# Four gathered tables of a graph kernel with their rows ordered by partition first and tile second

**Profile.** How to read it: one execution, slowest core, us unless ns; L and a number is a source line. 1 busy time by engine, 2 the same in 40 slices (tenths; PEclk the granted TensorE clock), 3 DMA queues, 4 the chain that set the end, 5 groups by cost and what they waited for, 6 DMA issues and landing times.

```text
span 4553.1 us, 97683 instructions
## 1 busy us (share of the span) xinstructions
PE 2868.8 (63%) x9778; PEld 2034.1 (45%) x9778; DVE 2409.9 (53%) x7855; ACT 1652.2 (36%) x6665; POOL 3133.8 (69%) x3310
## 2 busy tenths in 40 slices
PE   5566666666636666666667666666667666666665
PEld 4455555555524444444444444444444344444444
DVE  6577777777654444444465444444446444444444
ACT  3244444444423333333355333333333333333332
POOL 3777777777447777777742777777772677777775
PEclk9667776777655555555588555555558655555555
DMA  4544444444232222222214222222224322222222
GB/s 139 135 130 129 129 130 130 130 128 129 61 60 55 56 55 55 55 55 55 55 71 177 55 55 55 55 55 55 55 54 156 114 55 55 55 55 55 55 55 68
DMA packets 210001, 373.35 MB, mean 82 GB/s; under 512 B 68219, under 2 KB 130429, under 8 KB 209454
## 3 DMA queue, kind: packets, MB, share of 16 engines
q0 software_dynamic: 114432, 262.84, 22.9%
q1 hardware_dynamic: 95022, 105.57, 7.8%
HBM read 301.27 MB, written 66.89 MB: 81 GB/s over the span
## 4 chain that ended last, share of the span: by engine, by line
PE 29%; DMA 28%; issue 21%; POOL 11%; DVE 7%; DVEq 2%; ACT 1%; POOLq 1%; SPq 1%; ACTq 0%
DMA span<-t_d,idx 24%; PE ps L1349 20%; POOL span L935 8%; PE ps L1375 2%; DMA span<-qv_d,idx 2%; POOL rows L935 2%; PE ps L1376 2%; DVE onehot L541 1%; PE ps L1290 1%; PE ps L1248 1%; DVE SUMS L665 1%; PE ps L1314 1%; DVEq L434 1%; POOL span L923 1%; DVE work L672 1%
## 5 line engine op out<-in xcount | busy, mean ns | idle before, releaser
L923 POOL DMA_INDIRECT span<-t_d,idx x2310 | 2182.5, 945 | 858.6 <-PE ps L1349 453.5
L1349 PE MATMUL ps<-span,onehot 128*128 128x128 f32 (+1 forms) x4704 | 1798.5, 489 | 1157.4 <-issue 644.9
L1349 PEld LDWEIGHTS ps<-span,onehot 128*128 128x128 f32 x4704 | 1173.6, 311 | 1783.3 <-issue 1073.1
L1032 ACT ACTIVATE rows<-span 128x128 f32 (+1 forms) x2352 | 729.9, 310 | 1984.8 <-DMA span<-t_d,idx 1937.7
L715 DVE TENSOR_TENSOR SUMS<-SUMS,ps 128x128 f32 (+1 forms) x2352 | 680.4, 289 | 1325.0 <-PE ps L1349 1312.5
L541 DVE TENSOR_SCALAR onehot<-iota_row,col 128x128 f32<-128x128 f32 x2352 | 752.0, 320 | 335.8 <-PE ps L1349 318.0
L935 POOL DMA_INDIRECT span<-qv_d,idx x672 | 665.1, 990 | 209.5 <-issue 194.7
L1248 PE MATMUL ps<-big,work 128*128 x1664 | 341.1, 368 | 270.6 <-DVE work L585 268.9
L1248 PEld LDWEIGHTS ps<-big,work 128*128 128x128 f32 x1664 | 292.0, 264 | 319.7 <-issue 319.7
L1016 ACT ACTIVATE idx<-col 128x1 int32 (+1 forms) x2310 | 429.1, 187 | 3.0 <-issue 0.8
L1041 ACT ACTIVATE onehot<-iota_row,near 128x128 f32<-128x128 f32 x832 | 284.9, 392 | 307.1 <-PE ps L1290 299.8
(11 more groups left out here) (200 smaller groups left out, 1691.2 us busy)
## 6 DMA issues: line engine op xcount, KB each, us to landing
span<-t_d SPq DMA_DIRECT2D x3584, 0.5 KB
t_d<-rows SPq DMA_DIRECT2D x98, 512.0 KB, 2.6
span<-t_d,idx POOLq DMA_INDIRECT x2310
span<-t_d SPq DMA_DIRECT2D x1792, 0.5 KB
work<-near_d SPq DMA_DIRECT2D x208, 128.0 KB, 3.2
span<-qv_d,idx POOLq DMA_INDIRECT x672, 2.9
qv_d<-rows SPq DMA_DIRECT2D x49, 128.0 KB, 1.7
rows<-qv_d,idx POOLq DMA_INDIRECT x160, 2.8
```

The source lines that it names most:

```text
L923: g.indirect_dma_start(ring[:, k % RING, 0:width], None, table, bass.IndirectOffsetOnAxis(ap=idx[:, k % RING:k % RING + 1], axis=0)).then_ ...
L1032: a.activation(where[:, bass.ds(at, 1), 0:width], rows_in.rearrange("p (a f) -> p a f", a=1), ACT.Copy).then_inc(done, 1)
L1349: t.matmul(ps[k % RING][:, 0:width], onehot[:, k % RING, :], rows_in, start=True, stop=True).then_inc(g["summed"], 1)
```

**Timings so far.**

- time, median of 3: 4559.54 us (4555.45 to 4560.89)
- profiled execution: time, span: 4555.16 us, 4553.1 us
- GpSimd busy: 69%
- TensorE busy (matmul): 63%
- VectorE busy: 53%
- ScalarE busy: 36%
- gathers of layers 1 to 3 (L923): 2310, mean 945 ns on GpSimd
- gathers of layer 0 (L935): 832, mean about 0.99 us on GpSimd
- granted TensorE clock, mean: 0.594
- store of a tile of layer 2's or 3's table: 512 KB, 2.6 us to landing
- store of a tile of layer 0's table: 128 KB, 1.7 us to landing
- DMA traffic: 373.35 MB, mean 82 GB/s

**Task.**

```python
edge_index = jnp.stack([src, dst])
h = jnp.maximum(_layernorm(x, axis=-1), 0.0)
x = x + _L0_gnn_ref(h, Wq, Wk, Wv, Wscale, src, dst)     # softmax(q[src]*k[dst]) over dst, times v[src]
h = jnp.maximum(_layernorm(x, axis=-1), 0.0)
x = x + _L1_gnn_ref(h, edge_index, edge_weight, W1_w, W1_b)
#   norm = deg_inv[src] * deg_inv[dst]; sum over dst of norm * (h[src] + h[src]*h[dst] @ W1.T + b1)
h = jnp.maximum(_layernorm(x, axis=-1), 0.0)
x = x + _L2_gnn_ref(h, weight, gate_weight, edge_weight1, src, dst, edge_type_8)
#   table row (src, rel) = (h[src] @ W2[rel]) * sigmoid(h[src] @ gate[rel])
h = jnp.maximum(_layernorm(x, axis=-1), 0.0)
x = x + _L3_gnn_ref(h, L3_gnn_W, edge_type_8, src, dst)  # table row (src, rel) = h[src] @ W3[rel]
```

**Modification.** Node n = 128 t + p had table row n; it now has row 49 p + t. The tables of layers 0, 2 and 3 are still stored one tile at a time, the pieces of the 128 partitions now 49 rows apart; a part of layer 1's table (13 or 10 tiles) is now one contiguous run in each partition. The row numbers are computed once at the start on VectorE, for all layers; the indices that SyncE reads for its edge tiles all come from one table with the new numbers, twice as large as the table of codes was.

```diff
--- before.py
+++ after.py
@@ -185,7 +185,7 @@
 
         win_d = dram("win_d", (EDGE_TILES + 1,), I32)
         tile_d = dram("tile_d", (2, EXTRA), I32)
-        code_d = dram("code_d", (EDGE_TILES * P,), I32)
+        code_d = dram("code_d", (EDGE_TILES, 2 * P), I32)
         rows_d = dram("rows_d", (EDGE_TILES, 4 * P))
         key_d = dram("key_d", (SCORES * P + 2,))
         near_d = dram("near_d", (SCORES * P,), BF16)
@@ -439,11 +439,14 @@
             v.wait_ge(s_edges, 12 * 16)
             link(v.tensor_scalar(ends[:], RI[:, :, 0, P - 1], 7, None, ALU.arith_shift_right))
             link(v.tensor_scalar(ends[:], ends[:], float(NODE_TILES - 1), None, ALU.min), "ends")
-            link(v.tensor_copy(R[:, :, 0:2, :], RI[:, :, 0:2, :]))
-            link(v.scalar_tensor_tensor(R[:, :, 2, :], RI[:, :, 1, :], float(RELS), RI[:, :, 2, :],
+            link(v.tensor_copy(R[:, :, 0, :], RI[:, :, 0, :]))
+            link(v.tensor_scalar(RI[:, :, 0, :], RI[:, :, 1, :], 7, None, ALU.arith_shift_right))
+            link(v.tensor_scalar(R[:, :, 1, :], RI[:, :, 1, :], float(NODE_TILES), None, ALU.mult))
+            link(v.scalar_tensor_tensor(R[:, :, 1, :], RI[:, :, 0, :], 1.0 - float(P * NODE_TILES), R[:, :, 1, :],
+                                        ALU.mult, ALU.add))
+            link(v.scalar_tensor_tensor(R[:, :, 2, :], R[:, :, 1, :], float(RELS), RI[:, :, 2, :],
                                         ALU.mult, ALU.add), "rows")
-            link(v.scalar_tensor_tensor(RI[:, :, 2, :], RI[:, :, 1, :], float(RELS), RI[:, :, 2, :],
-                                        ALU.mult, ALU.add), "code")
+            link(v.tensor_copy(RI[:, :, 1:3, :], R[:, :, 1:3, :]), "code")
 
             link(v.tensor_copy(endsf, ends[:]))
             link(v.tensor_tensor(lower, endsf.unsqueeze(1).to_broadcast([P, EXTRA, CHUNKS]),
@@ -1430,8 +1433,9 @@
             sp.dma_start(key_d[SCORES * P + 1:SCORES * P + 2].rearrange("(a b) -> a b", a=1), minus1[:, 1:2]).then_inc(s_key, 16)
 
             sp.wait_ge(dve_step, mark["code"])
-            sp.dma_start(code_d[0:nfull * P].rearrange("(c p i) -> p c i", p=P, i=P), RI[:, 0:CHUNKS - 1, 2, :]).then_inc(s_code, 16)
-            sp.dma_start(code_d[nfull * P:EDGE_TILES * P].rearrange("(p i) -> p i", i=P), RI[0:CTAIL, CHUNKS - 1, 2, :]).then_inc(s_code, 16)
+            sp.dma_start(code_d[0:nfull, :].rearrange("(c p) f -> p c f", p=P),
+                         RI[:, 0:CHUNKS - 1, 1:3].rearrange("p c k i -> p c (k i)")).then_inc(s_code, 16)
+            sp.dma_start(code_d[nfull:EDGE_TILES, :], RI[0:CTAIL, CHUNKS - 1, 1:3].rearrange("p k i -> p (k i)")).then_inc(s_code, 16)
             sp.wait_ge(dve_step, mark["kept"])
             for j in range(2):
                 sp.dma_start(tile_d[j].rearrange("(p a) -> p a", a=1), few[0:EXTRA, j:j + 1]).then_inc(s_scratch, 16)
@@ -1449,10 +1453,10 @@
                 def body(s, k, r):
                     for w in waits:
                         sp.wait_ge(w, s + 1)
-                    sp.dma_start(table[bass.ds(s * P, P), :], staged_rows[:, k, :]).then_inc(d["stored"][k], 16)
+                    sp.dma_start(table[:, bass.ds(s, 1), :].rearrange("p a f -> p (a f)"), staged_rows[:, k, :]).then_inc(d["stored"][k], 16)
                 staged(sp, NODE_TILES, TILES, [(0, body)])
 
-            store(d0, qv_d, qv_out, [d0["qv"]])
+            store(d0, qv_d.rearrange("(p t) f -> p t f", p=P), qv_out, [d0["qv"]])
 
             sp.wait_ge(s_key, 16 * 6)
             sp.wait_ge(d0["k"], NODE_TILES)
@@ -1484,7 +1488,7 @@
                 if g % BPACKS == HROWS and g // BPACKS + 1 < BLOCKS:
                     load_keys(g // BPACKS + 1)
 
-            t1 = t1_d.rearrange("(t p) f -> p t f", p=P)
+            t1 = t1_d.rearrange("(p t) f -> p t f", p=P)
             for n, (a, b) in enumerate(PARTS[H_PARTS:] + PARTS[:H_PARTS]):
                 sp.wait_ge(s_t1, n + 1)
                 sp.dma_start(t1[:, a:b, :], Tst[:, a:b, :]).then_inc(s_t1d, 16)
@@ -1494,9 +1498,9 @@
 
             pick_regs = [sp.alloc_register(f"pick{j}") for j in range(16)]
 
-            def help_gather(g, source, table, last, width, written):
-
-                sp.dma_start(picks, bass.AP(source.tensor, ASSISTED[0] * P, [[0, 1], [PERIOD * P, ASSISTS], [1, P]])).then_inc(s_picks, 16)
+            def help_gather(g, kind, table, last, width, written):
+
+                sp.dma_start(picks, bass.AP(code_d.tensor, (2 * ASSISTED[0] + kind) * P, [[0, 1], [2 * PERIOD * P, ASSISTS], [1, P]])).then_inc(s_picks, 16)
                 for d, n in written:
                     sp.wait_ge(d, n)
                 sp.wait_ge(s_picks, 16 * (g["turn"] + 1))
@@ -1512,12 +1516,12 @@
                 staged(sp, ASSISTS, len(ASSISTED), [(0, body)])
 
             sp.wait_ge(s_code, 32)
-            help_gather(g1, src, t1_d, N - 1, F + 1, [(s_t1d, 16 * len(PARTS))])
-            store(d2, t2_d.rearrange("(n r) f -> n (r f)", r=RELS), rel_out, [d2["dve"], d2["act"]])
-            help_gather(gr2, code_d, t2_d, NPAD * RELS - 1, F, table_waits(d2))
-            store(d3, t3_d.rearrange("(n r) f -> n (r f)", r=RELS), rel_out, [d3["dve"], d3["act"]])
-
-            help_gather(gr3, code_d, t3_d, NPAD * RELS - 1, F, table_waits(d3))
+            help_gather(g1, 0, t1_d, NPAD - 1, F + 1, [(s_t1d, 16 * len(PARTS))])
+            store(d2, t2_d.rearrange("(p t r) f -> p t (r f)", p=P, r=RELS), rel_out, [d2["dve"], d2["act"]])
+            help_gather(gr2, 1, t2_d, NPAD * RELS - 1, F, table_waits(d2))
+            store(d3, t3_d.rearrange("(p t r) f -> p t (r f)", p=P, r=RELS), rel_out, [d3["dve"], d3["act"]])
+
+            help_gather(gr3, 1, t3_d, NPAD * RELS - 1, F, table_waits(d3))
             tiles = out[0:full, :].rearrange("(t p) f -> p t f", p=P)
             cuts = [XBATCH // 2, 3 * XBATCH // 4, XBATCH]
             a = 0
```

**Predicted.** The prediction took the kernel, where the change acts most, to wait for DMA: layer 1's table stores before the first gather. Terms -8 + 1.5 + 1 = -5.5 us gave 4554 us, range 4541 to 4566.

**After the run.** New time over old: 0.9979, so close to no change.

The changed kernel takes 4550.69 us (median of 17 runs, 4542.31 to 4556.66) against 4560.66 us for the kernel before in 17 runs beside it: ratio 0.9979, 95% interval 0.9971 to 0.9986, so 6 to 13 us less. The forecast was 4554 us, with "within 0.2%" as the likeliest outcome.

The account below looks back on a forecast made before the run.

Parts of the forecast that it names:

- within 0.2%: Outcome for the whole kernel: time within 0.2% of the kernel before, given a chance of 0.70.
- this wait as the place: Layer 1's first gather waits 18.35 us after VectorE's scaling for the last of four table stores to land.
- a saving that lies wholly on the chain: At layer 1's first gather: nothing else running that it could wait for, so the remaining saving counts fully.
- the saving at 8 us: Layer 1's table store: 3.24 MB at 245 to 284 GB/s, last landing near 1310 instead of 1318.5 us.
- 1.5 us back: Layer 1's store queue: weight loads start sooner and may overlap the last part, 1.5 us lost.
- 1 us for three more VectorE operations: Kernel start: three operations become six, about 2.3 us more, mostly hidden behind SyncE's issue of X; 1 us charged.
- the other tables' new order would not matter: Other tables' stores keep their piece per partition, four buffers hide landing; gathers read the same random rows and should not move.
- The feared 0.02 us on each gather: Slower case: rows at a stride of 49 cost 2310 gathers of the last three layers 46 us, giving 4600; slower, chance 0.10.
- The sum of -5.5 us: Whole kernel: -8 for the store, +1.5 for weight loads, +1 for VectorE work, hence 4554 us.
- the three outcomes named: Whole kernel: faster by over 0.2% (chance 0.20), within 0.2% (0.70), slower (0.10).

**Why the prediction was nearly right, and which term was too small.**

The main cause of the result is the store of layer 1's table. In the kernel before, the first gather of layer 1 waits for four stores whose pieces are single rows of 516 bytes; the last lands 18.35 us after its issue. With one run of up to 6,708 bytes per partition it lands after 5.62 us, and the gather starts 12.7 us sooner after VectorE is done. Giving only this table the new order brought the whole gain (ratio 0.9976 of the kernel before, the full change has 0.9979); keeping the new order but storing single rows again brought none (1.0001). Most of the slowness is not the number of pieces: with the degree factor left out of the table, the same 6,272 pieces of 512 bytes landed after 8.74 us (one execution).

- The forecast named this wait as the place, and a saving that lies wholly on the chain. That held: layers 2 and 3 only moved forward with it (layer 3's last table store 3555.7 us before, 3549.6 us after, the span's end 5.6 us earlier).
- It sized the saving at 8 us, taking 245 to 284 GB/s, the first two slices of the short-piece stores, as the rate of the long ones. This is the term that missed. The long pieces ran at 407 to 426 GB/s, and the saving was 12.7 us. The working itself, bytes over a rate from the first flow on, was sound: the 512-byte pieces did run at 270 to 301 GB/s, and there the last store landed at 1309.4 us, where the forecast had 1310. At 270 to 301 GB/s the stores still lag behind VectorE's scaling; at over 400 they nearly keep up with it. A rate for long pieces was to be had elsewhere in the same trace: the store of the row lists, 1,536 KB in pieces of 2 KB, ran near 410 GB/s. The DMA view of the kernel before, 8 to 32 us, has it in its last slices, behind the load of X in pieces of 512 bytes at 280 to 300:

```profile
GB/s 325 331 339 269 306 192 68 201 386 311 290 283 297 294 283 294 294 287 290 297 283 294 287 290 270 278 289 287 93 157 336 413 406 413 406 410 228 13 0 0
```

- It gave 1.5 us back for the 1 MB of weight loads that share the queue. In the kernel before, moving these loads away did not shorten the landing (18.52 against 18.35 us) nor the time beyond the noise (ratio 0.9996, interval 0.9987 to 1.0005). In the changed kernel the last store takes 5.62 us where the three before it take 3.4 to 4.0, so a loss of some 1.6 us there is possible; it was not tried alone.
- It charged 1 us for three more VectorE operations at the start and held them to be mostly hidden. The work grew by 2.1 us, and the first gather started 0.4 us later in the profiles. But that start lies between 120.6 and 128.5 us in the six profiles of full kernels, 120.6 and 128.1 us in two whose first 60 us have identical code, so 1 us can be neither confirmed nor denied by it.
- It held that the other tables' new order would not matter. With only those tables in the new order the kernel took 4559.33 us, ratio 1.0001, interval 0.9992 to 1.0010, so any cost is at most 5 us. The feared 0.02 us on each gather of the last three layers, 46 us, did not come: 945 ns before, 944 ns after. The 7.8 us by which layer 0 ended later in the profile after did not come back in that run: 1118.4 us from first gather to end, where the kernel before has 1118.7. Four single traces with the old order have 1114.0 to 1118.7 us and three with the new one 1118.4 to 1126.1 us, so a few us remain possible.
- The sum of -5.5 us came to -10 us (6 to 13 us by the interval), a ratio of 0.9979 and so just over the bound of 0.2%, which the interval includes; by the median, the likeliest of the three outcomes named was not the one that came. The time lies inside the range of 4541 to 4566 us. With the measured 12.7 us in place of 8 the sum is -11.7 us, since what the weight loads cost is already in the 12.7 and the 1.5 us must not be given back again. That is 1.7 us from the -10 us and inside the interval; the rest is not resolved.

The Trainium skill, "DMA: Bandwidth & Descriptors", section "Specifications", puts the smallest transfer for full rate at 512 bytes. This case disagrees: stores in pieces of 516 bytes ran mostly at 120 to 190 GB/s, pieces of 512 at 270 to 301 and runs of 6,708 bytes at 407 to 426. The Trainium skill, "DMA: Bandwidth & Descriptors", section "How a descriptor splits into AXI transactions", says that a piece is cut into transactions of 256 bytes with a leftover, and that a read which starts off a 256-byte boundary fetches bytes that it does not use. No run here shows such transactions. The pieces of 512 bytes, whose rate was about double, still started 516 bytes apart in SBUF, where the store reads; so the cost of unaligned reads alone does not explain the slow store, and no run separates a leftover from the place in the table.

**What to carry to other kernels.**

Where a stage waits for a table to reach memory, look at the rate in the DMA view against that of other transfers in the same trace. Before the change the engines were 90% busy or more from 1296 us on, mostly at less than half the 410 GB/s that the store of the row lists reached, and here that meant a problem of pieces, not of bytes. The DMA view of the kernel before, 1280 to 1326 us, busy tenths:

```profile
DMA  0000000000000099999999999999999999632112
```

A row of 129 numbers was stored at half the rate of one of 128. A run over several rows avoids that, and so may keeping the odd column elsewhere, which no working kernel here tried. Judge a gain of a few us by the wait that it removes and by experiments with many runs, since single profiles with the same order of layer 0's table differed here by up to 7.7 us in that layer.

**What was not expected of the hardware.**

- 516-byte pieces start at 272 to 293 GB/s in their first full slice and sag to mostly between 120 and 190 within about 3 us, in every kernel that has them, with the row order of before and with the new one. Pieces of 512 bytes did not sag in the one execution that has them.
- SyncE was held by its own issues: of the issues of layer 1's four stores the longest took 4.50 us of its time before, 0.34 us after, and 1.78 us with 512-byte pieces.
- With the weight loads moved away from the store, 2,146 of 8,584 packets were gone from the 46 us around it, and the last store landed no sooner, 18.52 against 18.35 us: the packets queued behind the store did not slow it.
